# Mamba phase of a two-layer tower: first scale in two halves with carried states, the scan's input in PSUM, convolution pieces one to a slot, silu in groups

### What does this kernel compute?

```python
def _mamba(x, in_w, conv_w, conv_b, xp_w, dt_w, dt_b, A_log, D_skip, out_w):
    xi, z = jnp.split(x @ in_w.T, 2, axis=-1)                 # 256 channels each
    xpad = jnp.pad(xi, ((0, 0), (D_CONV - 1, 0), (0, 0)))
    xc = conv_b + sum((xpad[:, k:k + T, :] * conv_w[:, k] for k in range(D_CONV)))
    xc = jax.nn.silu(xc)
    dt, Bm, Cm = jnp.split(xc @ xp_w.T, [dtr, dtr + D_STATE], axis=-1)   # 16 states
    dt = jax.nn.softplus(dt @ dt_w.T + dt_b)
    A = -jnp.exp(A_log)
    def step(h, inp):
        dt_t, B_t, C_t, x_t = inp
        h = h * jnp.exp(dt_t[:, :, None] * A) + (dt_t * x_t)[:, :, None] * B_t[:, None, :]
        return (h, jnp.einsum('bds,bs->bd', h, C_t))
    ...
    y = ys.transpose(1, 0, 2) + xc * D_skip
    return y * jax.nn.silu(z) @ out_w.T
...
for i in range(in_w.shape[0]):
    s = 2 ** i
    o = _mamba(x[:, ::s, :], ...)
    if s > 1:
        o = _interp_linear(o, T)
    outs.append(o)
h = jnp.concatenate(outs, axis=-1) @ fusion_w.T + fusion_b + x
...  # layer norm of h
```

### Which lines change?

The first scale is cut in two halves of 512 positions, so that there are four segments of 8, 8, 8 and 4 units; a row still has 28 units of 2,048 elements. After each unit of the first half VectorE copies the last states into `carry`, and the second half's scans start from them, one for each state. The product with B goes into a PSUM tile `ups`, one channel half at a time, and the scan reads it there and writes `hb`; a unit is now product, scan, product, scan. `yps` and `yg` are cut to segments, and `xc` of the first scale has one buffer in place of two. `xi` and `z` are copied out of `stage` unsilued; two groups per row then apply silu in place, in SBUF. `plan` puts the pieces of `xi` one behind a unit and moves most of the others.

```diff
-        FIRST_UNIT = [sum(UNITS[:s]) for s in range(SCALES)]
+        SEGS = [(s, t, min(HALF, LEN[s])) for s in range(SCALES) for t in range(0, LEN[s], HALF)]
+        NSEG = len(SEGS)
+        NS = [UW // t for _, _, t in SEGS]
...
-        yps = ps("y", [P, DT2, UW])
+        ups = ps("u", [P, UW])
+        yps = ps("y", [P, DT2, HALF])
...
-            at[2] += items("xi", 1) + items("xi", 2) + items("z", 1) + items("z", 2)
-            at[6] += items("xp", 1)
-            at[8] += items("ct", 1) + items("dt", 1)
-            at[10] += items("xp", 2)
-            at[11] += items("ct", 2) + items("dt", 2)
-            at[12] += items("z")
+            at[2] += items("xi", 1, (0,))
+            at[3] += items("xi", 1, (1,))
+            at[5] += items("xi", 2)
+            at[6] += items("z")
+            at[7] += items("xp", 1)
+            at[8] += items("ct", 1) + items("z", 1, (0,))
+            at[9] += items("dt", 1)
+            at[10] += items("out", 0)
+            at[11] += items("xp", 2) + items("z", 1, (1,)) + items("z", 2)
+            at[12] += items("ct", 2)
+            at[13] += items("dt", 2)
             if nxt:
-                at[13] += items("turn")
-                at[14] += items("xi")
-                at[15] += items("xp")
-                at[16] += items("ct")
-                at[17] += items("dt", 0, (0, 1))
-                at[21] += items("dt", 0, (2, 3))
-            at[18] += items("out")
-            at[26] += items("out", 1)
+                at[12] += items("turn")
+                for j in range(PIECES[0]):
+                    at[13 + j] += items("xi", 0, (j,))
+                at[17] += items("xp")
+                at[18] += items("ct")
+                at[19] += items("dt", 0, (0, 1))
+                at[23] += items("dt", 0, (2, 3))
+            at[18] += items("out", 1)
+            at[26] += items("out", 2)
...
-                        ins = nc.scalar.activation(xc[s][kr][:, d, t:t + wd], src[:, at:at + wd], ACT.Silu,
+                        ins = nc.scalar.activation(xc[s][:, d, t:t + wd], src[:, at:at + wd], ACT.Identity,
                                                    bias=cols[:, 0, s, d:d + 1])
...
-                        ins = nc.scalar.activation(sz[s][:, d, t:t + wd], src[:, at:at + wd], ACT.Silu)
+                        ins = nc.scalar.activation(sz[s][:, d, t:t + wd], src[:, at:at + wd], ACT.Copy)
...
+            def silu(n, which):
+                act.wait_ge(s_taken, n)
+                for buf in which:
+                    rows = buf[:].rearrange("p d t -> p (d t)")
+                    nc.scalar.activation(rows, rows, ACT.Silu).then_inc(s_silu, 1)
+                nc.scalar.preload_act_table_set("natural_log_exp_and_others")
...
+                    if u == SILU_A:
+                        silu(n, [xc[1], xc[2], sz[0]])
+                    if u == SILU_B:
+                        silu(n, [sz[1], sz[2]] + ([xc[0]] if nxt else []))
...
+            def keep_states(b, u):
+                r = u % 2
+                wd = SEGS[0][2]
+                dve.wait_ge(s_scan, (b * NU + (u + 1)) * DT2)
+                nc.vector.tensor_copy(carry[:, :, u * NS[0]:(u + 1) * NS[0]], hb[:, r, :, wd - 1::wd]).then_inc(s_carry, 1)
...
-                    if u == 0 and prev:
-                        dve.wait_ge(s_ready, base)
-                    elif prev or u >= 2:
-                        dve.wait_ge(s_ready, base + (slot_at(at, u - 1, prev) + QUART))
-                    shape = [P, DT2, NS[s], LEN[s]]
-                    nc.vector.tensor_tensor(hb[:, r].rearrange("p d (n t) -> p d n t", n=NS[s]),
-                                            work[:].rearrange("p (n t) -> p n t", n=NS[s]).unsqueeze(1).to_broadcast(shape),
-                                            dtx[s][:].unsqueeze(2).to_broadcast(shape), ALU.mult).then_inc(s_u, 1)
-                    dve.wait_ge(s_u, i + 1)
-                    dve.wait_ge(s_da, i + 1)
-                    every = hb[:, r].rearrange("p d c -> p (d c)")
-                    nc.vector.tensor_tensor_scan(every, da[:, r].rearrange("p d c -> p (d c)"), every, 0.0,
-                                                 ALU.mult, ALU.add).then_inc(s_scan, 1)
+                    for d in range(DT2):
+                        if prev or u or d:
+                            dve.wait_ge(s_scan, i * DT2 + d)
+                        shape = [P, NS[g], wd]
+                        nc.vector.tensor_tensor(ups[:].rearrange("p (n t) -> p n t", n=NS[g]),
+                                                work[:].rearrange("p (n t) -> p n t", n=NS[g]),
+                                                dtx[s][:, d, t:t + wd].unsqueeze(1).to_broadcast(shape),
+                                                ALU.mult).then_inc(s_u, 1)
+                        if d == 0:
+                            if 1 <= u <= CARRIED:
+                                keep_states(b, u - 1)
+                            if 2 <= u <= CARRIED + 1:
+                                dve.wait_ge(s_carry, b * CARRIED + (u - 1))
+                            if t:
+                                dve.wait_ge(s_carry, b * CARRIED + (v + 1))
+                            if u == 0 and prev:
+                                dve.wait_ge(s_ready, base)
+                            elif prev or u >= 2:
+                                dve.wait_ge(s_ready, base + (slot_at(at, u - 1, prev) + QUART))
+                            dve.wait_ge(s_da, i + 1)
+                        dve.wait_ge(s_u, i * DT2 + (d + 1))
+                        if t:
+                            for m in range(NS[g]):
+                                q = v * NS[g] + m
+                                cut = slice(m * wd, (m + 1) * wd)
+                                ins = nc.vector.tensor_tensor_scan(hb[:, r, d, cut], da[:, r, d, cut], ups[:, cut],
+                                                                   carry[:, d, q:q + 1], ALU.mult, ALU.add)
+                        else:
+                            ins = nc.vector.tensor_tensor_scan(hb[:, r, d, :], da[:, r, d, :], ups[:], 0.0, ALU.mult, ALU.add)
+                        ins.then_inc(s_scan, 1)
...
-                        pe.wait_ge(s_u, b * NU + (u + 1))
+                        pe.wait_ge(s_u, (b * NU + (u + 1)) * DT2)
                         spread(b, u + 1)
```

More of the change, by code:

```diff
@@ L1410, in mamba_phase @@
         LEN = [SEQ >> s for s in range(SCALES)]
-        NS = [UW // t for t in LEN]
+        SEGS = [(s, t, min(HALF, LEN[s])) for s in range(SCALES) for t in range(0, LEN[s], HALF)]
+        NSEG = len(SEGS)
+        NS = [UW // t for _, _, t in SEGS]
         UNITS = [ST // n for n in NS]
-        FIRST_UNIT = [sum(UNITS[:s]) for s in range(SCALES)]
+        FIRST_UNIT = [sum(UNITS[:g]) for g in range(NSEG)]
+        LAST_SEG = [max(g for g in range(NSEG) if SEGS[g][0] == s) for s in range(SCALES)]
+        CARRIED = UNITS[0]
         NU = sum(UNITS)
@@ L1431, in mamba_phase @@
         xts = [sb(f"xts{s}", [P, TAPS - 1 + LEN[s]]) for s in range(SCALES)]
-        xc = [[sb(f"xc{s}_{k}", [P, DT2, LEN[s]]) for k in range(2 if s == 0 else 1)] * (1 if s == 0 else 2)
-              for s in range(SCALES)]
+        xc = [sb(f"xc{s}", [P, DT2, LEN[s]]) for s in range(SCALES)]
         sz = [sb(f"sz{s}", [P, DT2, LEN[s]]) for s in range(SCALES)]
@@ L1482, in mamba_phase @@
         s_splits = sem("bc_split_steps")
+        s_silu = sem("silu_done")
+        s_carry = sem("states_carried")
         s_sp = sem("softplus_parts")
@@ L1549, in mamba_phase, with seg_of @@
         END = use_base(LAST) + slot_at(FINAL, NU, True)
[L1550 to L1554, removed]
+        TAIL = items("out", 3) + items("fuse")
+        def seg_of(u):
+            g = max(g for g in range(NSEG) if u >= FIRST_UNIT[g])
+            return g, u - FIRST_UNIT[g]
         def batches(main, eng):
@@ L1650, in split, with softplus @@
                 go()
-            def softplus(b, s, p, kr, first):
+            def softplus(b, s, p, first):
                 n = SEQ if s == 0 else DT2 * LEN[s]
@@ L1734, in main @@
                         elif kind == "dt" and (j % 2 or s == 2):
-                            softplus(row, s, j // 2 if s == 0 else 0, 1 - k if s == 0 else k, s > 0 and not prev)
-                    if u == 7 and prev:
+                            softplus(row, s, j // 2 if s == 0 else 0, s > 0 and not prev)
+                    if u == 8 and prev:
                         finish(b - 1, 1 - k)
@@ L1740, in _ @@
             for p in range(2):
-                softplus(0, 0, p, 0, True)
+                softplus(0, 0, p, True)
             batches(main, pool)
@@ L1748, in _, with consume @@
         def _(act):
-            def consume(n, bank, use, b, kr, first):
+            def consume(n, bank, use, b, first):
                 kind, s, j = use
                 src = stage[bank]
-                if kind in ("xi", "z") and j == 0 and not first:
```

(111 more changed lines are left out.)

89 lines of the change are left out of this document (45 added, 44 removed).

### Where does the old version spend its time?

How to read it: one execution, slowest core, us unless ns; L and a number is a source line. 1 busy time by engine, 2 the same in 40 slices (tenths; PEclk the granted TensorE clock), 3 DMA queues, 4 the chain that set the end, 5 groups by cost and what they waited for, 6 DMA issues and landing times. The chain is left out here.

```text
span 11774.4 us, 135744 instructions
## 1 busy us (share of the span) xinstructions
PE 8920.8 (76%) x45089; PEld 5492.8 (47%) x45281; DVE 5827.3 (49%) x7616; ACT 5261.8 (45%) x9120; POOL 4621.9 (39%) x2514
## 2 busy tenths in 40 slices
PE   5578888888999913666666766667666659999999
PEld 4422222222476602444444444444444446666666
DVE  2266666666222133666666666666666662222222
ACT  1124444444311202566665656565656653333333
POOL 7601111001132064667766667776666740000000
PEclk6579999999767956888888888888888889999999
DMA  2222111212001221000000000000000000000000
GB/s 86 60 31 34 30 26 31 34 31 33 16 14 30 69 70 36 1 4 5 4 4 5 4 5 4 5 4 5 3 3 4 4 14 15 7 9 9 7 9 7
DMA packets 211219, 227.08 MB, mean 19 GB/s; under 512 B 29193, under 2 KB 163505, under 8 KB 210248
## 3 DMA queue, kind: packets, MB, share of 16 engines
q1 hardware_dynamic: 182008, 169.50, 6.8%
q0 software_dynamic: 28672, 50.72, 1.5%
HBM read 139.32 MB, written 88.87 MB: 19 GB/s over the span
## 5 line engine op out<-in xcount | busy, mean ns | idle before, releaser
L1944 DVE TENSOR_TENSOR_SCAN m_hb<-m_da,m_hb 128x2048 f32<-128x2048 f32 x448 | 2091.9, 4669 | 15.4
L1938 DVE TENSOR_TENSOR m_hb<-m_work,m_dtx 128x2048 f32<-128x2048 f32 x448 | 1021.2, 2279 | 1410.5 <-PE m_stage L2049 1257.6
L2049 PE MATMUL m_stage<-g_ident,m_hb 128*128 128x128 f32 x7168 | 1209.5, 305 | 624.0 <-ACT m_t_relu L1788 468.8
L1824 ACT ACTIVATE m_weighed<-m_stage,m_ct 128x256 f32<-128x256 f32 x3584 | 1416.9, 481 | 581.6 <-PE m_stage L2049 579.5
L593 ACT ACTIVATE a_pt<-a_score 128x1024 f32<-128x1024 f32 x1024 | 1036.6, 1023 | 1331.9 <-PE a_score L770 1328.9
L656 DVE TENSOR_REDUCE a_tops<-a_work 128x1 f32<-128x512 f32 x2048 | 1280.5, 684 | 434.5 <-PE a_work L743 419.9
L2065 PE MATMUL m_y<-g_ident,m_weighed 128*128 128x128 f32 x7168 | 1201.3, 299 | 366.7 <-ACT m_weighed L1824 356.4
L2049 PEld LDWEIGHTS m_stage<-g_ident,m_hb 128*128 128x128 f32 x7168 | 927.6, 157 | 926.2 <-ACT m_t_relu L1788 484.2
L2065 PEld LDWEIGHTS m_y<-g_ident,m_weighed 128*128 128x128 f32 x7168 | 926.9, 155 | 689.0 <-ACT m_weighed L1824 469.9
L1840 ACT ACTIVATE m_da<-m_dt,m_decay 128x1023 f32<-128x1023 f32 (+2 forms) x1536 | 1100.3, 798 | 106.9 <-POOL m_dtx L1673 106.9
L2323 DVE SCALAR_TENSOR_TENSOR t_h<-t_down,t_comb,t_h 128x128 f32<-128x128 f32 x1024 | 288.4, 344 | 1573.4 <-PE t_down L2379 1573.4
(11 more groups left out here) (289 smaller groups left out, 12390.4 us busy)
## 6 DMA issues: line engine op xcount, KB each, us to landing
part_rows<-a_parts SPq DMA_DIRECT2D x32, 768.0 KB, 3.9
a_qs<-part_rows SPq DMA_DIRECT2D x96, 256.0 KB, 9.0
a_ks<-part_rows SPq DMA_DIRECT2D x96, 256.0 KB, 8.8
slots_x<-e_zeros SPq DMA_DIRECT2D x20, 512.0 KB, 4.8
x_rows<-slots_x SPq DMA_DIRECT2D x16, 640.0 KB
slots_y<-x_outs SPq DMA_DIRECT2D x16, 640.0 KB, 4.5
first_layer_out<-g_h SPq DMA_DIRECT2D x16, 512.0 KB, 3.3
m_hl<-first_layer_out SPq DMA_DIRECT2D x16, 512.0 KB, 4.0
```

Of the source, the lines that this page charges most:

```text
L1824: ins = nc.scalar.activation(weighed[:, i, cut], stage[bank][:, cut], ACT.Copy, scale=ct[s][:, t // P, q:q + 1])
L1938: nc.vector.tensor_tensor(hb[:, r].rearrange("p d (n t) -> p d n t", n=NS[s]), work[:].rearrange("p (n t) -> p n t", n=NS[s]).unsqueeze(1) ...
L1944: nc.vector.tensor_tensor_scan(every, da[:, r].rearrange("p d c -> p (d c)"), every, 0.0, ALU.mult, ALU.add).then_inc(s_scan, 1)
L2049: ins = nc.tensor.transpose(stage[bank][:, to:to + P], hb[:, u % 2, d, at:at + P], g.ident[:])
```

### How long did it take before?

| what | value |
|---|---|
| time, median of 3 (lowest to highest) | 11778.21 us (11774.79 to 11778.72) |
| profiled execution, its own time | 11776.12 us |
| its span in the profile | 11774.4 us |
| granted TensorE clock, mean over the span | 0.847 |
| Mamba stretch with the units (4623 to 9690 us) | 5067 us, 16 rows: 317 us a row |
| busy in that stretch: PE, DVE, ACT, POOL | 3464.52, 3348.96, 3066.69, 3402.31 us |
| granted TensorE clock in that stretch | 0.84 |

### Did it help?

Change in run time: -2.3%.

The changed kernel takes 11500.97 us (median of 4 runs, 11495.45 to 11522.43) against 11778.28 us before: 277 us less, a ratio of 0.9769 with a 95% interval of 0.9752 to 0.9785. The profiled execution took 11522.43 us, its span is 11520.7 us. From the first to the last of the units' transposes the stretch shrank from 5027 us (4623.0 to 9650.2) to 4774 us (4625.1 to 9399.3), 298 us a row, and that is the whole difference of the spans (253.7 us). The earlier table's window ran 40 us further.

What follows compares the result with a forecast made beforehand. Undisturbed units were taken as VectorE-bound, 6.7 us, the rest of a row as stops. 400 + 170 + 80 - 180 = 470, with TensorE's slow running 550 us less: 11230 us, 10900 to 11560 in 8 of 10 cases.

Steps and rivals of the forecast that it cites:

- the stops for softplus would go, 400 us back: Mamba stretch: ScalarE's waits for GpSimd's softplus, 524 us scaled, shorten with the product in PSUM and pieces further apart; 400 back.
- the way to the other side: Units: one PSUM tile delays B's spread 2.2 us in most of 448 units, softplus waits stay; near 12100 us, slower 0.11.
- Convolution pieces one to a unit, 170 us back: Mamba units: pieces fill TensorE's gap in each unit; half of ScalarE's 345 us scaled wait, 170 us, comes back.
- The scan's excess over 4.42 us, 80 us back: VectorE's scans: time above the undisturbed 4.42 us is 112 us; 80 expected back with one operand less from SBUF.
- 80 us more because TensorE runs slow after long stops: TensorE in the Mamba stretch: slow running after each long stop lifts the gain from 470 to 550 us.
- Silus in place, 80 us: ScalarE: in-place silus of 7168 elements a row, less two table loads, cost some 5 us a row or 80 us.
- VectorE's second product, extra starts and state copies, 100 us: VectorE: each unit's second product and scan, carried scans' extra starts and state copies cost 6 us a row, 100 us.

### Why the prediction had the direction and missed the size

The prediction said 11230 us, 550 less; 277 less was measured.

**What made it faster.** The main cause is that the scan's second operand lies in PSUM. With the product tile put back in SBUF, and nothing else, the changed kernel took 12045.65 us, 545 us more than with PSUM and 267 more than the kernel before. What PSUM takes away is a conflict between VectorE, when it reads two operands from SBUF, and GpSimd: GpSimd's multiply and subtract of 128x1024 took between 2.36 and 6.26 us before and 2.36 us on every line after, and the scan of 512 took 1.84 us from SBUF and 1.27 us from PSUM. Sorted by what ran beside them, the instructions of the traces say the same. Before, GpSimd's multiplies and subtractions of 128x1024 took 2.34 us with no scan beside them and 4.77 us in the mean beside one; after, 2.36 us beside one. With the product back in SBUF the scan of 512 took 1.27 us with no GpSimd instruction beside it and 2.62 us beside one (over 90% of its length), and after 1.27 us either way. The Trainium skill, "GPSIMD Engine Reference", Specifications, says that GpSimd's SBUF interfaces are shared with VectorE and that instructions with two SBUF inputs contend with it; the trace agrees, with the numbers just given. The forecast that the stops for softplus would go, 400 us back, was right in kind: ScalarE's wait for GpSimd's result fell from 465.3 to 31.8 us over 14 rows. How much of that is the freed GpSimd and how much the wider spacing of the pieces was not told apart: with the product in SBUF and the new spacing the wait was 145 us. Not all of the 545 us is this wait: of the 33.6 us a row that the product in SBUF costs, some 18 lie in two units where ScalarE waits for GpSimd's softplus, and 8.7 in one where TensorE waits 10.8 us for VectorE and its lengthened scans.

**What took half of it back.** Two steps of the sum failed: it had no term for the order of TensorE's work at segment starts, which cost some 120 us, and its term for the convolution, 170 us back, gave nothing (next paragraph). I had named the delay of B's spread by product, scan, product as the way to the other side, but looked for it in most of 448 units, where it is slack, and gave it no place in the sum. TensorE waits for it at the four segment starts of a row: there VectorE first waits to gate the old segment's output, then works product, scan and product before TensorE may spread B, and the rest of the transposes queue behind the spread for 4.8 to 5.4 us (before: 2.5 to 3.4 us, at three starts). With the spread moved behind the four groups of transposes, and nothing else, the changed kernel took 11241.41 us, 260 us less, and 15.4 of the 18.1 us that a row gained lie at three of the four starts; at the other the unit got no shorter without the wait. The same move gave the kernel before 53 us (11721.15 us). The difference, 207 us, is not all the change's own cost: the kernel before gained 7.7 us a row at its starts and lost 7.0 us again where ScalarE waits for softplus. At the starts alone the cost rose from 7.7 to 15.2 us a row, some 120 us. With the order put right in both kernels the change is worth 480 us. VectorE's own length is not the cause: with one of its two products left out, 551 us of work, the time fell by 36 us.

**Convolution pieces one to a unit, 170 us back.** Wrong, nothing came back: with the pieces grouped as before the changed kernel took 11480.94 us, no different. The step took TensorE's gap in a unit, some 1.93 us, for free time. It is a wait for a stage bank that ScalarE frees only after its Exps, and a piece needs that bank too. One to a unit, the convolution's matmuls even ran longer, 504 us in all against 410 us before and 405 us with the pieces grouped again.

**The scan's excess over 4.42 us, 80 us back.** It went, but the two halves' fixed costs took its place: 2088.5 us of scans against 2087.4. Nor did it matter much, since VectorE does not set the pace in most units.

**80 us more because TensorE runs slow after long stops.** Nothing of it shows in TensorE's work: its granted clock over the units rose from 0.84 to 0.87, but it was busy for 3452 us after and 3456 us before.

**Silus in place, 80 us.** Too high: with the silus and all their table loads left out the time fell by 46 us.

**VectorE's second product, extra starts and state copies, 100 us.** It was put in as time on the path, which most of it is not. The busy time is there: a unit without stops takes 7.17 us (2 x (1.23 + 2.29), plus gaps) against 6.64. The Trainium skill, "VectorE: DVE Perf Modes", section on the TRN2 errata, gives (N + 151)/0.96 ns for an fp32 `tensor_tensor` add; the trace agrees for a product of 1,024, of PSUM and SBUF into PSUM (1224 by the formula, 1231 measured), so that cutting one in two costs a fixed term once more, here 2 x 1.231 - 2.279 = 0.18 us. But it hardly shows: without the carry the kernel took 11515.39 us, no gain, and without the second product 36 us less. Not in my sum at all were the first scale's Exps, four of 512 in place of two of 1,023; making them two gave 26 us, too little to tell from nothing.

The terms do not close exactly. What did not come (170 us of convolution, 80 of the scan, 80 for TensorE's slow stretches) or came unforeseen (some 120 of the order) is more than the shortfall of 273 us. Against it stand 34 us of silus, most of the 100 us of VectorE that did not show, and perhaps the softplus stops: ScalarE's wait, scaled to the stretch, fell by some 490 us where I had put 400 (an estimate, 465.3 x 5067/4500 less 31.8 x 4775/4250). How much of that wait was time on the path was not separated.

### What carries over to other kernels?

When an instruction is cut in two and another engine's release moves behind the second half, look for the release where the pipeline has just run empty (here the segment starts), and not only in the steady state; and try the instruction that must wait for it last in the waiting engine's order, behind the work that needs no release. What such a move gains depends on the next stop: the same one gave 260 us here and 53 us in the kernel that still stopped for softplus. A gap in an engine's row is room for new work only if that work does not need what the gap is waiting for. Where VectorE scanned two SBUF operands beside a busy GpSimd, one of them in PSUM freed both.

### What did the runs show of the hardware that was not expected?

With shorter scans more of the loss fell on VectorE and less on GpSimd. With scans of 2,048 elements from SBUF the scan lost little (4.67 us in the mean against 4.42 with no GpSimd instruction beside it) and GpSimd's eleven instructions took 41.6 us instead of 26.3. With scans of 1,024 and 512 from SBUF, VectorE lost 13% and 45% (2.588 against 2.286 us, 1.839 against 1.267 us), and GpSimd's sum was 34.8 us. That is a mean over scans with and without GpSimd beside them: the disturbed ones took 2.77 and 2.62 us, so a scan of 512 lost more than its own length.
